# Cross attention of a decoder: head stacks built on chip by one-hot products, one head per step

## The diff under test

`cross_prepare` and `cross_attend` go, and one phase `cross` of two blocks comes. Q and K are now split into two float32r parts. No DRAM scratch is used: a one-hot matrix (PICK) picks the rows for each stack in TensorE, 32 rows for each head position (pos % 4), and ScalarE and VectorE evict the stacks. A head's score product has 32 rows of the array, at row offset 32 * (pos % 4), in place of 96 or 128. The maxima are turned by TensorE and copied to a table MT, and are subtracted by a product of its own (`less_max`) into the same bank; the decay of layer 1 has a product too (`decay_q`) and float32r diagonal blocks (`bias`). The row maximum is a plain reduction of one head in one instruction, 23 heads ahead (LEAD). The exponential is taken of one head at a time. All values are spread once, in the preparation.

```diff
-        def cross_prepare(L, stats): ...
-        def cross_attend(L, last_parts): ...
+        LEAD = 23
+        def cross(cx, L, stats):
...
+            QS = own("QS", B * 4 * S, F32R)
+            KS = own("KS", B * 4 * S, F32R)
...
+                    def stacks(js):                      # 8 per group of 512 tokens, 4 groups
+                        for j in js:
+                            g, k, x = stack_of(j)
...
+                            for a in range(2):
+                                last = pe.matmul(bank(1, j % 4), PICKS[:, k, a, x, :], parts[g % 2][:, k, a, :],
+                                                 start=(a == 0), stop=(a == 1))
+                            last.then_inc(n_("stackp"), 1)
...
+                    def score(h, t):
+                        b, g, r = place(h)               # r = 32 * (pos % 4)
+                        q0 = P * t if causal else 0
+                        pe.matmul(PS[:, 3 + slot(h) % 3, t * S:t * S + S - q0],
+                                  KS[r:r + 32, bass.ds(stack_col(b, g) + t * P, P)],
+                                  QS[r:r + 32, bass.ds(stack_col(b, g) + q0, S - q0)],
+                                  start=(t == 0), stop=True, skip_group_check=True)
+                    def less_max(h, t):
...
+                                  SEL[r:r + 32, k * P:(k + 1) * P],
+                                  MT[r:r + 32, (b % 2) * S + q0:(b % 2 + 1) * S],
+                                  start=False, stop=True, skip_group_check=True)
+                    def score_q(a, t):
...
+                                  QS[r:r + 32, bass.ds(stack_col(b, g) + t * P, P)],
+                                  KS[r:r + 32, bass.ds(stack_col(b, g), KEYS[t])],
+                    def decay_q(a, t):
...
+                        pe.matmul(PS[:, a % 3, S * t:S * t + S], EQ[r:r + 32, t * P:(t + 1) * P],
+                                  SEL[r:r + 32, 0:S], start=False, stop=True, skip_group_check=True)
+                    def bias(bk, parts):
...
+                        for a in range(parts):
+                            last = pe.matmul(diagonal(bk), DEC[:, a * P:(a + 1) * P], over(DIST[:, :], 2),
+                                             start=False, stop=True, skip_group_check=True)
...
+                    def step(first, second, lead, late):
...
+                        for t in range(2):
+                            if first is not None:
+                                score(first, t)
+                            if second is not None:
+                                less_max(second, t)
+                            if lead is not None:
+                                score_q(lead, t)
+                            if late is not None and not causal:
+                                decay_q(late, t)
+                        if second is not None:
+                            bias(3 + slot(second) % 3, 2).then_inc(n_("S"), 1)
+                        if late is not None:
+                            bias(late % 3, 1).then_inc(n_("A"), 1)
...
+                    for a in range(LEAD):
+                        step(None, None, a, a - 1 if a else None)
+                    maxima(0)
+                    step(0, None, None, LEAD - 1)
+                    for n in range(NH):                  # NH = 128 heads
...
+                        step(at_most(n + 1), n, at_most(n + LEAD), at_most(n + LEAD - 1) if n else None)
...
+                        dve.tensor_reduce(M[b % 2][:, :, pos_],
+                                          PS[:, a % 3, 0:NCOL].rearrange("p (x c) -> p x c", x=NBLK), AX_X,
+                                          ALU.max).then_inc(n_("max"), 1)
...
+                        act.activation(PT[:, h % 8, 0:NCOL], PS[:, 3 + slot(h) % 3, 0:NCOL], ACT.Exp)\
+                            .then_inc(n_("exp"), 1)
```

More of the change, by code:

```diff
@@ L12 @@
 I32 = mybir.dt.int32
+F32R = mybir.dt.float32r
 P = 128
@@ L571, in spread_values @@
[L571 to L613, removed]
+        LEAD = 23
+        OF_ACT = (1, 0, 1, 1, 0, 1, 1, 0)
+        NH = B * H
+        VBALL = VA[:, :].rearrange("p (b t h c) -> p b t h c", b=B, t=KTILE, h=H)
+        def cross(cx, L, stats):
+            causal = L == 0
+            z = f"y{L}_"
+            n_ = lambda s: sem(z + s)
+            KT = 1 if causal else KTILE
+            NCOL = 3 * P if causal else 2 * S
+            DIAG = slice(0, 3, 2) if causal else slice(0, 4, 3)
+            KEYS = [P, S] if causal else [S, S]
+            NBLK = 3 if causal else 2
+            def own(name, n, dt=F32):
+                return cx.enter_context(nc.sbuf_tensor(f"{name}{L}", [P, n], dt))
+            QS = own("QS", B * 4 * S, F32R)
+            KS = own("KS", B * 4 * S, F32R)
+            SEL = own("SEL", 4 * KT * P, F32R)
+            EQ = own("EQ", S, F32R)
+            MT = own("MT", 2 * S, F32R)
+            DEC = own("DEC", 2 * P, F32R)
+            DIST = own("DIST", P, F32R)
+            parts = [own(f"parts{u}_", 4 * G, F32R)[:, :].rearrange("p (k a t) -> p k a t", k=2, a=2) for u in range(2)]
+            PICK = own("PICK", 16 * P, F32R)
+            PICKS = PICK[:, :].rearrange("p (k a g m) -> p k a g m", k=2, a=2, g=4)
+            cut, at = arena(cx, 8300)
+            MASK = cut(P, BF16)
+            MX = cut(2 * P).rearrange("p (t i r) -> p t i r", t=2, i=4)
+            M = [cut(NBLK * H).rearrange("p (t h) -> p t h", t=NBLK) for _ in range(2)]
+            start_of_rest = at[0]
+            KX = cut(4 * KT * P)
+            KX5 = KX.rearrange("p (g t i r) -> p g t i r", g=4, t=KT, i=4)
+            KX4 = KX.rearrange("p (x i r) -> p x i r", x=4 * KT, i=4)
@@ L614, in cross_prepare @@
             gap = cut(P)
             gapi = cut(P).bitcast(I32)
[L616 to L620, removed]
+            posi = cut(2).bitcast(I32)
+            pos = cut(2)
+            vhl = cut(4).rearrange("p (t a) -> p t a", t=2)
+            dec = cut(4)
             hn = [cut(G) for _ in range(NG)]
             hT = [cut(G) for _ in range(2)]
-            qk = [cut(2 * G).rearrange("p (k t) -> p k t", k=2) for _ in range(3)]
@@ L624, in cross_prepare @@
-            cg = [VA[:, NT * D + 2048 + u * G:NT * D + 2048 + (u + 1) * G] for u in range(2)]
+            cg = [cut(G) for _ in range(2)]
             bq = cut(1)
[L626 to L673, removed]
@@ L704, in _ @@
-                    pool.wait_ge(clear, 13 if L == 0 else 3)
-                    for g in range(NG):
-                        pool.wait_ge(sem(z + "hn"), g + 1)
-                        s_ = slice(g * G, (g + 1) * G)
-                        pool.tensor_tensor(tiles(X[:, s_]), tiles(X[:, s_]), over(row(f"bo{L}"), GT), ALU.add)\
-                            .then_inc(sem(z + "xb"), 1)
-                    for b in range(2):
-                        pool.wait_ge(sem(z + "v"), 1)
-                        spread_values(pool, b, sem(z + "VB"))
+                    zero, table = n_("zeroed"), n_("table")
@@ new lines, in _ @@
+                    pool.memset(blank, 0.0).then_inc(n_("blank"), 1)
+                    pool.wait_ge(n_("blank"), 1)
+                    for k in range(2):
+                        for a in range(2):
+                            for g in range(4):
+                                to = blanks[:, k, a, g, :].rearrange("p (i c d) -> p i c d", i=4, c=4)
+                                of = ident[:, :].rearrange("p (i d g) -> p i d g", i=4, g=4)[:, :, :, g]
+                                for c in ((0, 1), (2, 3), (0, 2), (1, 3))[2 * k + a]:
+                                    pool.tensor_copy(to[:, :, c, :], of).then_inc(n_("picks"), 1)
@@ new lines, in _ @@
+                    for b in range(B):
+                        pool.memset(VBALL[:, b], 0.0).then_inc(zero, 1)
+                    pool.memset(KX, 0.0).then_inc(zero, 1)
+                    pool.memset(MX, 0.0).then_inc(zero, 1)
+                    if causal:
+                        pool.memset(MASK, 0.0).then_inc(zero, 1)
+                    else:
+                        pool.iota(gapi, pattern=[[-1, P]], base=0, channel_multiplier=1).then_inc(n_("iota"), 1)
+                        pool.iota(posi, pattern=[[P, 2]], base=0, channel_multiplier=1).then_inc(n_("iota"), 1)
@@ new lines, in _ @@
+                    pool.wait_ge(zero, B)
+                    for b in range(B):
+                        for jj in range(2):
+                            v = VBALL[:, b].rearrange("p t (x j c) e -> p (t x) j c e", j=2, c=4)
+                            pool.memset(v[:, :, jj, :, 16 * jj + DH:16 * jj + DH + 1], 1.0)\
+                                .then_inc(n_("ones"), 1)
+                    pool.wait_ge(zero, B + (3 if causal else 2))
+                    for g in range(4):
+                        pool.memset(KX5[:, g, :, :, 2 * g:2 * g + 2], -1.0).then_inc(table, 1)
@@ L715, in _, with stack_of, evicted, stack_home @@
+                def stack_of(j):
+                    g, x = divmod(j, 8)
```

(206 more changed lines are left out.)

613 lines of the change are left out of this document (282 added, 331 removed).

## What the kernel has to compute

```python
def cross(q_in, ctx, causal, time_decay):           # per batch, heads H=16, Dk=8, S=256
    Q, K, V = proj(q_in, wq, bq), proj(ctx, wk, bk), proj(ctx, wv, bv)
    scores = einsum('bhqd,bhkd->bhqk', Q, K) / sqrt(8)
    if causal: scores = where(key <= query, scores, -inf)                   # layer 0
    else:      scores = scores - time_decay * abs(pos[:, None] - pos[None, :])   # layer 1
    attn = softmax(scores, axis=-1)
    return einsum('bhqk,bhkd->bhqd', attn, V) @ wo.T + bo
# x = x + linear attention + FFN; x = x + cross(L=0); x = x + memory read (top 8 of 512);
# x = x + causal linear attention + FFN; x = x + cross(L=1); x = x + mixture of 64 experts (top 8)
```

## Baseline

| | |
|---|---|
| median of 3 runs | 1138.88 us (1136.65 to 1141.54) |
| profiled execution, time / span | 1131.58 us / 1129.8 us |
| PE busy / weight load / VectorE / ScalarE / GpSimd | 797.9 / 483.9 / 588.2 / 373.0 / 184.3 us |
| mean granted TensorE clock | 0.84 |
| DMA | 73.65 MB; 16 queues' time 23.9% |

### One profiled run, no edit

The page is one execution under the profiler, slowest core; times in us unless marked ns, Lnnn a source line. Parts: engine busy times, 40 slices in busy tenths (PEclk is TensorE's granted clock), DMA queues, the critical chain, the costliest instruction groups (busy, mean ns, idle before and its releaser), DMA issues. The chain is left out here.

```text
span 1129.8 us, 14915 instructions
## 1 busy us (share of the span) xinstructions
PE 797.9 (71%) x5094; PEld 483.9 (43%) x5094; DVE 588.2 (52%) x2111; ACT 373.0 (33%) x587; POOL 184.3 (16%) x309
## 2 busy tenths in 40 slices
PE   4657521766586994887645117888897599999998
PEld 3536300544364563444443005666675233333333
DVE  4553841454364596698459224556563433343333
ACT  3332310333244662100415003434354233333333
POOL 3331700011012116342344000001010000000000
PEclk9959655788788698898778558989998899999999
DMA  4000033111100000000002431111000377777774
GB/s 166 1 1 20 27 121 112 45 54 59 57 8 2 1 1 1 0 1 1 1 21 59 110 113 49 44 47 53 34 3 15 88 168 169 169 169 172 168 174 105
DMA packets 38129, 73.65 MB, mean 65 GB/s; under 512 B 3866, under 2 KB 29082, under 8 KB 31654
## 3 DMA queue, kind: packets, MB, share of 16 engines
q1 hardware_dynamic: 38054, 72.70, 23.9%
HBM read 63.44 MB, written 7.86 MB: 63 GB/s over the span
## 5 line engine op out<-in xcount | busy, mean ns | idle before, releaser
L963 DVE CUSTOM_DVE_ANT_0 AR<-PS,AR 128x256 bf16<-128x256 f32 (+1 forms) x512 | 174.4, 388 | 217.2 <-PE PS L860 215.0
L875 PE MATMUL PS<-AR 128*128 128x256 bf16 (+1 forms) x512 | 129.0, 280 | 113.7 <-DMA AR<-AR 113.7
L1021 ACT ACTIVATE AR<-PS 128x768 f32<-128x768 f32 (+1 forms) x128 | 117.1, 917 | 248.2 <-PE PS L880 247.9
L1680 DVE TENSOR_TENSOR AR<-AR 128x512 f32<-128x512 f32 x128 | 88.5, 692 | 149.0 <-ACT AR L1703 135.2
L860 PE MATMUL PS<-AR 96*128 96x256 bf16 (+1 forms) x512 | 105.3, 294 | 54.7 <-DMA AR<-parts 50.5
L1717 PE MATMUL PS<-AR 128*128 128x512 f32 x256 | 135.2, 610 | 11.1 <-DVE AR L1680 11.1
L1760 PE MATMUL PS<-AR 128*128 128x512 f32 x256 | 131.4, 596 | 0.0
L1703 ACT ACTIVATE AR<-PS 128x512 f32<-128x512 f32 x128 | 76.4, 597 | 157.3 <-PE PS L1760 157.2
L875 PEld LDWEIGHTS PS<-AR 128*128 128x128 bf16 x512 | 53.2, 104 | 137.6 <-issue 121.4
L880 PE MATMUL PS<-AR 128*128 128x128 bf16 x768 | 83.5, 229 | 0.0
L1717 PEld LDWEIGHTS PS<-AR 128*128 128x128 f32 x256 | 40.2, 189 | 85.5 <-DVE AR L1680 84.4
(11 more groups left out here) (253 smaller groups left out, 1204.7 us busy)
## 6 DMA issues: line engine op xcount, KB each, us to landing
AR<-gates SPq DMA_DIRECT2D x64, 512.0 KB
AR<-parts SPq DMA_DIRECT2D x48, 192.0 KB
AR<-parts SPq DMA_DIRECT2D x16, 576.0 KB
parts<-AR SPq DMA_DIRECT2D x16, 384.0 KB, 10.3
VA<-in_ctxT SPq DMA_DIRECT2D x8, 256.0 KB, 2.9
AR<-in_wup SPq DMA_DIRECT2D x32, 64.0 KB, 1.9
AR<-in_wdown SPq DMA_DIRECT2D x32, 64.0 KB, 2.0
W<-in_wts SPq DMA_DIRECT2D x2, 768.0 KB, 8.6
```

Of the source, the lines that this page charges most:

```text
L875: pe.matmul(bk[:, t * S:t * S + S - q0], KS[:, bass.ds(slot(b) + pos * S + t * P, P)], QS[:, bass.ds(slot(b) + pos * S + q0, S - q0)], sta ...
L963: last = dve.tensor_tensor_reduce(junk[:, 2 * (pos % 4) + t, 0:KEYS[t]], PS[:, pos % 2, t * S:t * S + KEYS[t]], bias[:, t, 0:KEYS[t]], 1.0 ...
L1021: act.activation(PT[:, n % 4, :, 0:NCOL], PS[:, 2 + 2 * (n % 2):4 + 2 * (n % 2), 0:NCOL], ACT.Exp)\
L1680: dve.tensor_tensor(hw[c % 2], chunk(CB[k % 3], c), si[c % 2], ALU.mult)\
```

## Expected

It took the kernel as bound by transfers where the change acts, then by TensorE's and VectorE's alternating work: 1139 - 164 + 20 (preparation) + 14 (lead) + 0 (steady step) = 1009 us, predicted as 1010, range 945 to 1080.

## Timing with the edit

The kernel now needs 2.1% more time.

The changed kernel takes 1172.4 us (median of 4, 1151.14 to 1177.65) where the kernel before takes 1137.77 us: ratio 1.0211, 95% interval 1.0152 to 1.0269. It is slower, since both intervals lie above 1; whether by more or by less than 2% they leave open. A second set of four runs gave 1164.08 us (1150.88 to 1175.18) beside 1132.9 us, ratio 1.0188 (1.0135 to 1.0241).

A forecast was written before the change was run, and what follows sets the result against it.

The forecast's parts named there:

- 164 us of waits on transfers go: Both layers' attention: TensorE's idle time ending with a DMA, 113.7 us before scores and 50.5 before max scores, is removed.
- Preparation costs 20 us more, the lead 14: Stack preparation adds 10 us per layer, 20 us in all; the lead's growth from 16 to 23 heads adds 14 us.
- A head costs 1.05 us in layer 1 and 0.95 in layer 0, as good as unchanged: 0 us: Steady step of the attention heads: 1.05 us a head in layer 1, 0.95 in layer 0, so 0 us change.
- The 1.07 us a head of layer 1 that the forecast started from: Layer 1 head in the kernel before, without transfers: 20 us x 14 records / 262 = 1.07 us.
- That the eight 32-row products overlap: Layer 1 step: eight of 11 products of 256 columns a head, on 32 rows at four offsets, may overlap.
- The strongest way to the other side: Float32r streams at float32 rate: layer 1 head 2.2 us, 145 us more, layer 0 some 60 more, about 1215 us; slower 0.07.

## Review

### Why the prediction was wrong

The forecast was 1010 us, with a range of 945 to 1080, and faster with a chance of 0.91. The kernel takes 1172.4 us, about 2% slower than before. The main cause of its being slower and not faster is that the layer 0 attention runs at half TensorE clock for all or most of its 128 heads. In one execution of the changed kernel the same step took 1.76 us a head at a granted clock of 0.50 and 1.11 us at 1.00. With three products of 128 rows added per step, in a column range that nothing reads, the clock came back, and the kernel took 1123.46 us; with the same three products on 32 rows the clock stayed at 0.50, and it took 1216.06 us. The clock is not the whole miss, though: with a burst of products ahead of the heads the kernel took 1108 to 1113 us in three of four executions, at a mean clock of 0.89 to 0.90, and that still lies above the range.

Below, a layer's attention is cut into preparation, maxima ahead (the lead), heads and end, in the profiled execution of 1177.65 us; for each part the waits on transfers of the kernel before are taken off first, as the forecast's sum did.

- **"164 us of waits on transfers go."** Right as a mechanism: score products that waited 113.7 and 50.5 us for a DMA over both layers wait 2.8 and 2.5 us for anything. But TensorE's busy time rose from 797.9 to 1008.4 us.
- **"Preparation costs 20 us more, the lead 14."** Both too low. Preparation took 53.1 us in layer 0, 21.7 of them a wait, and 62.9 in layer 1, 28.8 of them a wait; now it takes 52.0 and 55.2: 42 us more over both. The lead took 34.7 us with a wait of 24.2, and 34.6 with one of 22.3; now it takes 22.0 and 26.0: 25 us more.
- **"A head costs 1.05 us in layer 1 and 0.95 in layer 0, as good as unchanged: 0 us."** This step failed, and it is most of the miss. The 128 heads took 220.7 us in layer 0 (1.72 a head) and 179.4 in layer 1 (1.40). Before they took 154.6 - 43.8 = 110.8 us (0.87 a head) and 175.3 - 23.4 = 151.9 us (1.19) without the waits. So the term that stood at 0 us measures 110 + 27 = 137 us, and in a second profiled execution, of 1154.16 us, where layer 0's heads took 193.1 us, 110 us. The 1.07 us a head of layer 1 that the forecast started from was read from one stretch of 20 us, and was low for the whole part. The sum as it came out is -164 + 42 + 25 + 137 + 4 at the ends of the layers = 44 us more in the attentions, where the forecast had 130 less.
- **Layer 0's part of that is mostly the clock.** The rows at hand showed half clock where TensorE was idle, and the forecast took it without a word that a TensorE without idle time has full clock. The changed kernel had PE busy 20.00 of 20 us at 0.50. A burst of 240 products of 128 rows ahead of the steps, with the steps untouched, gave 1112.32 us in the median, and 1.09 us a head over 60 us at full clock behind it. At 1.10 us a head, an estimate from this and the 1.11 above, 128 heads take 141 us: 80 us less than the 220.7 measured, 52 less than the 193.1, and the kernel would be at about 1100 us. The other 30 us of layer 0 are a step that is longer at full clock too.
- **Layer 1's part is a longer step.** At full clock the products of a step take 0.99 us where the score work before took 0.79. That the eight 32-row products overlap was right: four start within 10 ns. The Trainium skill's page "TensorE: Matmul & The Clock Gate", section "Part 3: Packing small matmuls — row/col tiling", says so of products in different row groups, and the trace agrees (741.98 to 741.99 us). What the forecast left out is that a round of four 256-column products takes 0.22 us and the three diagonal ones 0.55. With only these three in bf16 the step fell to 0.87 us and layer 1's stage by 17.5 us, so that much was their type (the kernel took 1149.76 us, part of the difference by layer 0's clock); the rest of the difference was not taken apart. What the missing transfers saved among layer 1's heads (23.4 us) was more than spent by the longer step: 175.3 us became 179.4.
- **The strongest way to the other side** was given as float32r at the float32 rate, 2.2 us a head in layer 1. Not so: at full clock a step there is 0.99 us, and a head with all that belongs to it 1.42. The sign came out by another way, half clock in a busy TensorE, which no sentence of the forecast had.

The same page of the Trainium skill has it, in the section "Why this matters for your kernels", that a TensorE kept busy comes to full clock, and stays there while there are no long idle gaps between products. The kernel before agrees (clock 1.00 from 820 to 840 us, PE busy 20.00 of 20). With the three 32-row products added, a measurement differs: the clock was at half over 180 us in which PE was busy 180.00, and the measurement decides.

What is left open: the experts' stage, whose text is the same, took 270.3 us and not 265.9 in both profiles of the changed kernel. Its first 20 us had a granted clock of 0.53 where before it was 0.81, which fits, but nothing was run for it. Nor was it tried what lies between 32 and 128 rows, or why the clock falls some 3 us into the lead of either layer. It is open too why layer 1's steps win full clock by themselves, 11 to 32 us behind their start in every profile, and layer 0's seldom. A step of layer 1 has eight 32-row and three 128-row products, one of layer 0 six and two. That the diagonal products of layer 1 are float32r is not the reason, as its heads won full clock with bf16 ones too.

### What to carry to other kernels

Before a wide product is cut into 32-row products that overlap, ask what it does to TensorE's clock: a busy share of 100% with the clock line at 5 means that the work on that engine may cost up to twice as much (here 1.6 times, 1.76 against 1.11 us a head), and a time per step read from full-clock rows must be checked against both. Where such a stage is slow, add a few wide products that nothing reads, or one burst, as a test: if the kernel gets faster for having more to do, it is the clock. And when waits are removed from an engine, price the new step on that engine first, from the weight loads and the element type up, since the gain is bounded by it; here 164 us of waits went, and 208 us of other work on the same path came.

### What the runs showed of the hardware

- Granted clock at 0.50 with PE busy 180.00 of 180 us, in steps of six 32-row float32r products, two 128-row bf16 ones of 256 columns and three more 32-row ones, bf16, of 128 columns. The same three on 128 rows: 1.00 from 204 us on, 20 us into the steps, and 93 us less for the kernel.
- Such a step can run at either clock for tens of us: 55 heads in 60 us at 1.00, later 33 in 60 us at 0.50, in one execution. Single executions of one kernel, the one with three 128-row products in each step of the lead, differ by up to 55 us (1131.87 us at a mean clock of 0.859, 1186.87 at 0.803).
- The median weight load of 128 columns was 189 ns in float32r and 98 ns in bf16 at full clock, and three products of 256 columns took 0.55 and 0.43 us. That fits float32r loads that are not wholly hidden behind the product before; no run shows it apart from the type.
- Reading one head of 384 or 512 columns from PSUM with one reduction took VectorE 559 and 692 ns; the exponential took ScalarE 491 and 597 ns. Both engines waited for TensorE in every variant.
